# Eight cores, a two-layer model: the linear-attention chunk loop laid out anew, and softmax attention's value products two steps behind with one eviction a window

### What is the reference?

```
# layer 0, per chunk of 128 tokens, 16 heads of 64, features m = 64
qp = relu(q @ proj); kp = relu(k @ proj)
aw = (qp @ kp.T) * tril
out = (qp @ kv_state + aw @ v) / (qp @ k_state + aw.sum(-1) + 1e-6)
kv_state += kp.T @ v;  k_state += kp.sum(0)
x = x + out @ Wout.T + where(selected, gelu(xn @ w_block), xn)
# layer 1
xn = layernorm(x)
attn = softmax(q @ k.T / 8 + rel_bias) @ v          # 16 heads, 2048 x 2048
ffn = shared SwiGLU + 4 of 16 experts, picked by sigmoid(xn @ router_w.T) in groups
x = x + attn + ffn
```

### Which lines change?

The chunk loop: scores in two groups of eight heads with one masking instruction each; the state is accumulated in PSUM by TensorE over all chunks and copied to bf16 by ScalarE, in two buffers, so that VectorE's additions go away; the sums of the keys' features are computed ahead of the loop by VectorE and put into the state's column by GpSimd; `ffn` and `out` get a bank for each half; the router's product has the 16 columns of weights as its stationary side and is transposed back (`lgt`); the inverse square root is a power on GpSimd in place of Ln and Exp on ScalarE; the normalized row is written by ScalarE; the bf16 copy for layer 1 by GpSimd. The order of all programs is new. The last chunk's tail is mixed with the 32 units of `v1`, whose evictions stand ahead of the router's sigmoid in ScalarE's program. The loads of x1 for the residual now wait for the first head pair's projection too. In attention the value products come two steps behind the scores, the filler skips step 7 of a window, and one instruction evicts both heads' sums of a window.

```diff
         e.dma_start(out=cb16, in_=rep("corr_bias")).then_inc(cb_ld, 16)
@@ -314,6 +321,7 @@
             if hp == 0:
 
                 e.wait_ge(p_v1, 32)
+                e.wait_ge(p_kq, 8)
                 e.wait_ge(a_sig, 1)
                 for t in range(NT):
                     e.dma_start(out=yacc[:, t, :], in_=x1_r[t]).then_inc(ya_ld, 16)
...
+
+    def pool_l0(e):
+        def ax(t):
+            e.wait_ge(xt_ld[t % 3], 16 * (t // 3 + 1))
+            e.tensor_scalar(xt[t % 3], xt[t % 3], aP[:, t:t + 1], bP[:, t:t + 1], ALU.mult, ALU.add).then_inc(g_ax, 1)
+            e.wait_ge(g_ax, t + 1)
+            e.tensor_tensor(xt[t % 3], xt[t % 3], boutb, ALU.add).then_inc(g_c1, 1)
+
+        def kscol(t):
+            if t >= 2:
+                e.wait_ge(p_cx, 3 * (t - 2) + 3)
+            if t >= 3:
+                e.wait_ge(g_c1, min(t + 1, NT))
+                e.wait_ge(g_xb, 2 * (t - 3))
+                e.wait_ge(g_pw, t - 2)
+            elif t == 2:
+                e.wait_ge(g_c1, 2 + 1)
+            for h2 in range(2):
+                r = slice(h2 * 64, h2 * 64 + 64)
+                e.tensor_copy(kvbf[t % 2][r].rearrange("p (i h w) -> p i h w", h=2, w=VW)[:, :, h2, 64],
+                              ksall[r, t - 1, :]).then_inc(g_ks, 1)
+                e.wait_ge(g_ks, 2 * (t - 1) + h2 + 1)
+
+        def xb(t):
+            for hf in range(2):
+                e.wait_ge(a_xf, 2 * t + hf + 1)
+                if hf == 0:
+                    e.wait_ge(p_ff, 2 * t + 2)
+                e.tensor_copy(xnT[:, 4 * hf:4 * hf + 4, t * 128:(t + 1) * 128],
+                              x1Tf[hf].rearrange("p (c q) -> p c q", c=4)).then_inc(g_xb, 1)
+
+        def pw(t):
+            e.wait_ge(d_s1, t + 1)
+            e.tensor_tensor(r10, va1[:, 0:1], mh1, ALU.pow).then_inc(g_pw, 1)
+
+        e.wait_ge(p_f, 32)
+        e.wait_ge(p_qk, 64)
+        for b in range(2):
+            e.memset(kvbf[b], 0.0).then_inc(g_z, 1)
+        e.memset(mh1, -0.5).then_inc(g_z, 1)
+        e.wait_ge(g_z, 3)
+        e.wait_ge(d_ks, NT - 1)
+        kscol(1)
+        e.wait_ge(bt_ld, 32)
+        e.wait_ge(d_ab, 2)
+        ax(0)
+        for t in range(NT + 2):
+            if t + 1 < NT:
+                ax(t + 1)
+            if 1 <= t < NT - 1:
+                kscol(t + 1)
+            if 2 <= t:
+                xb(t - 2)
+            if 1 <= t <= NT:
+                pw(t - 1)
+            if t == 11:
+                e.wait_ge(p_kv, 10)
+                e.dma_start(out=wv1, in_=wv1_r).then_inc(wv1_ld, 16)
+            if t == 13:
+                e.wait_ge(p_kv, 12)
+                e.dma_start(out=wk00, in_=wk1_r[0]).then_inc(wk_ld[0], 16)
+                e.dma_start(out=wq00, in_=wq1_r[0]).then_inc(wq_ld[0], 16)
...
+        def kv(t):
+            e.wait_ge(a_kn, t + 1)
+            if t:
+                e.wait_ge(a_kv, 2 * t)
+            for i in range(NP):
+                for h2 in range(2):
+                    hd = 2 * i + h2
+                    k = e.matmul(bank(3)[h2 * 64:h2 * 64 + 64, i * 64:(i + 1) * 64], kpn_r(t)[:, i, h2 * 64:h2 * 64 + 64],
+                                 v65[:, t, hd * VW:hd * VW + 64], start=(t == 0 and i == 0), stop=True, skip_group_check=True)
             k.then_inc(p_kv, 1)
...
         def ffn(t, hf):
-            take(own7, (a_g, 2 * t + hf + 1))
+            if t >= 2:
+                e.wait_ge(d_c3, 2 * (t - 2) + hf + 1)
+            if t == 1:
+                e.wait_ge(a_g, hf + 1)
+                k = e.matmul(bank(4 + hf), xnT[:, ci, t * 128:(t + 1) * 128], wblk[:, ci, hf * 512:(hf + 1) * 512],
...
+                k = e.transpose(bank(7)[:, c4 * 128:(c4 + 1) * 128], xn1f[:, ci * 128:(ci + 1) * 128], ident_f32[:])
             k.then_inc(p_xt, 1)
 
         def lg(t):
-            take(own5, (d_lg, t + 1))
             e.wait_ge(a_xf, 2 * t + 2)
             for ci in range(8):
-                k = e.matmul(bank(5)[:, 0:16], x1Tf[ci // 4][:, (ci % 4) * 128:(ci % 4 + 1) * 128], rwf[:, ci * 16:(ci + 1) * 16],
+                k = e.matmul(bank(7)[0:16, 0:128], rwf[:, ci * 16:(ci + 1) * 16], x1Tf[ci // 4][:, (ci % 4) * 128:(ci % 4 + 1) * 128],
                              start=(ci == 0), stop=(ci == 7))
             k.then_inc(p_lg, 1)
+
+        def lgt(t):
+            e.wait_ge(a_lg, t + 1)
+            e.transpose(bank(7)[:, 0:16], lgs[0:16, 0:128], ident_f32[0:16, 0:16]).then_inc(p_lt, 1)
+
+        def v1u(n):
+            t, hf = n // 2, n % 2
...
+        def v1u(n):
+            t, hf = n // 2, n % 2
+            if n == 0:
+                e.wait_ge(wv1_ld, 16)
+                e.wait_ge(d_mk, 2 * NT)
+                e.wait_ge(d_nm, 3 * NT)
+                e.wait_ge(a_kv, 2 * (NT - 1))
+            if n >= 4:
+                e.wait_ge(a_v1, n - 3)
+            e.wait_ge(g_xb, 2 * t + 2)
+            for ci in range(8):
+                k = e.matmul(bank(n % 4), xnT[:, ci, t * 128:(t + 1) * 128], wv1[:, ci, hf * 512:(hf + 1) * 512],
+                             start=(ci == 0), stop=(ci == 7))
...
-        for s in range(512 + 1):
+        for s in range(512 + 2):
             hp = s // 64
             if s + 1 < 512:
                 qk(s + 1)
-            if s >= 1:
-                av(s - 1)
+            if s >= 2:
+                av(s - 2)
             if s < 512 and hp + 1 < NP:
 
 
                 q = s % 16
-                if q == 7 and s >= 16:
+                if q == 8 and s >= 16:
                     e.wait_ge(d_ot, s // 16)
-                if q == 0 or q == 7:
-                    fill = kq(hp + 1, 2 * ((s % 64) // 16) + q // 7)
+                if q == 0 or q == 8:
+                    fill = kq(hp + 1, 2 * ((s % 64) // 16) + q // 8)
                     next(fill)
-                if q < 14:
+                if q == 9:
                     next(fill)
-            if s % 16 == 4 and s >= 16:
+                if q < 14 and q != 7:
+                    next(fill)
+            if s % 16 == 5 and s >= 16:
                 ot(s // 16 - 1)
...
+        def kvb(t):
+            if t == 0:
+                e.wait_ge(g_z, 2)
+            e.wait_ge(p_kv, t + 1)
+            if t:
+                e.wait_ge(p_cx, 3 * t)
             for h2 in range(2):
                 r = slice(h2 * 64, h2 * 64 + 64)
-                e.copy(kvbf[r].rearrange("p (i h w) -> p i h w", h=2, w=VW)[:, p0:p0 + n, h2, :],
-                       kv32[r].rearrange("p (i h w) -> p i h w", h=2, w=VW)[:, p0:p0 + n, h2, :]).then_inc(a_kv, 1)
+                e.copy(kvbf[(t + 1) % 2][r].rearrange("p (i h w) -> p i h w", h=2, w=VW)[:, :, h2, 0:64],
+                       bank(3)[r].rearrange("p (i w) -> p i w", w=64)).then_inc(a_kv, 1)
...
     def act_l1(e, a, prev):
         e.wait_ge(d_lg, NT)
         e.activation(spl.rearrange("p (c x) -> p c x", c=8), logit, AF.Sigmoid).then_inc(a_sig, 1)
-        e.wait_ge(p_cx, 48)
-        v1h = v1.rearrange("p t (h w) -> p t h w", w=VW)
-        for n in range(32):
-            t, hf = n // 2, n % 2
-            e.wait_ge(p_v1, n + 1)
-            e.copy(v1h[:, t, hf * 8:(hf + 1) * 8, 0:64], bank(n % 6).rearrange("p (h w) -> p h w", w=64)).then_inc(a_v1, 1)
         e.wait_ge(d_sel, 1)
...
+        for t in range(NT - 1):
+            d(e.tensor_reduce(ksall[:, t, :], kpT[:, :, t * 128:(t + 1) * 128], AX.X, ALU.add))
+            if t:
+                prev()
+                e.wait_ge(d_ks, t)
+                e.tensor_add(ksall[:, t, :], ksall[:, t, :], ksall[:, t - 1, :]).then_inc(d_ks, 1)
+            else:
+                prev()
+                e.tensor_copy(ksall[:, t, :], ksall[:, t, :]).then_inc(d_ks, 1)
...
+        def mask(t, g):
+            u = 2 * t + g
+            if t:
+                e.wait_ge(p_cx, 3 * t - 1 + g)
+            e.tensor_tensor(awm[g].rearrange("p (n q) -> p n q", q=128), ps[:, 0:1024].rearrange("p (n q) -> p n q", q=128),
+                            bc(tri3[:, 0:128], 1, 8), ALU.mult).then_inc(d_mk, 1)
...
         def newton(t):
-            e.wait_ge(a_r1, t + 1)
-            d(e.tensor_mul(n1, r10, r10))
-            prev()
-            d(e.tensor_mul(n1, n1, va1[:, 0:1]))
+            e.wait_ge(g_pw, t + 1)
+            d(e.tensor_scalar(n1, r10, r10, va1[:, 0:1], ALU.mult, ALU.mult))
             prev()
             d(e.tensor_scalar(n1, n1, -0.5, 1.5, ALU.mult, ALU.add))
             prev()
+            if t:
+                e.wait_ge(a_xn, t)
             d(e.tensor_mul(r1, r10, n1))
             prev()
-            if t:
-                e.wait_ge(p_xt, 2 * t)
-            else:
-                e.wait_ge(rel_st, 16)
-            e.tensor_scalar(xn1f, xt[t % 3], mv1[:, 0:1], r1, ALU.subtract, ALU.mult).then_inc(d_xf, 1)
+            e.tensor_scalar(nb1, mv1[:, 0:1], r1, -1.0, ALU.mult, ALU.mult).then_inc(d_r1, 1)
 
         def lgv(t):
-            e.wait_ge(p_lg, t + 1)
+            e.wait_ge(p_lt, t + 1)
...
             e.wait_ge(p_av, 16 * w + 16)
             if w >= 2:
```

(88 more changed lines are left out.)

233 lines of the change are left out of this document (77 added, 156 removed).

### What did one profiled run look like?

One profiled execution on the slowest core, in us unless ns is written; L12 is line 12 of the kernel. 1 busy time (PEld: TensorE's weight loads), 2 busy tenths in 40 slices (PEclk: granted clock), 3 DMA queues, 4 the chain that ended last, 5 costly groups with the idle time before them and its releaser, 6 DMA issues.

```text
span 2753.7 us, 31735 instructions; the slowest of 8 cores (2732.2 to 2753.7 us)
## 1 busy us (share of the span) xinstructions
PE 2182.3 (79%) x10626; PEld 937.3 (34%) x10626; DVE 1159.5 (42%) x2045; ACT 893.2 (32%) x1141; POOL 198.6 (7%) x181
## 2 busy tenths in 40 slices
PE   1699656565696888888888699999679769869889
PEld 0244333333441222222222144444334324324334
DVE  4570443444337666666666512213223213213223
ACT  1135333333334777777777511010110110100110
POOL 0000211111006000000000100000000000000000
PEclk9999887778797999999999899999889989989999
DMA  7125110113034201110000163110232132242233
GB/s 171 33 41 83 40 39 32 35 36 69 31 68 139 46 1 38 38 38 16 23 31 1 22 94 54 24 31 1 44 49 31 31 62 31 31 61 31 31 54 123
DMA packets 99355, 127.37 MB, mean 46 GB/s; under 512 B 21888, under 2 KB 71680, under 8 KB 99072
## 3 DMA queue, kind: packets, MB, share of 16 engines
q0 software_dynamic: 82192, 63.19, 15.9%
q1 hardware_dynamic: 17008, 62.16, 6.5%
HBM read 171.47 MB, written 17.05 MB: 68 GB/s over the span
## 4 chain that ended last, share of the span: by engine, by line
PE 65%; ACT 13%; issue 8%; DVE 8%; DMA 6%; POOL 1%; DVEq 0%; ACTq 0%; SPq 0%; POOLq 0%
PE ps L705 25%; PE ps L717 12%; ACT arena L866 10%; PE ps L632 5%; PE ps L425 4%; DMA arena<-up_w 4%; PE ps L534 3%; PE ps L525 3%; PE ps L621 3%; PE ps L402 2%; PE ps L607 2%; PE ps L655 2%; PE ps L551 2%; DVE arena L1178 2%; DVE arena L1147 1%
## 5 line engine op out<-in xcount | busy, mean ns | idle before, releaser
L705 PE MATMUL ps<-arena 128*128 128x512 bf16 x3072 | 692.1, 389 | 158.1 <-DMA arena<-up_w 144.0
L866 ACT ACTIVATE arena<-ps 128x1024 bf16<-128x1024 f32 x512 | 518.0, 1024 | 209.8 <-PE ps L621 196.0
L705 PEld LDWEIGHTS ps<-arena 128*128 128x128 bf16 x3072 | 306.1, 100 | 542.9 <-issue 198.6
L1178 DVE TENSOR_TENSOR arena<-arena 128x1024 bf16<-128x1024 bf16 x512 | 375.5, 740 | 235.9 <-ACT arena L866 234.9
L783 ACT ACTIVATE arena<-ps 128x512 bf16<-128x512 f32 x192 | 114.7, 597 | 991.0 <-PE ps L705 991.0
L632 PE MATMUL ps<-arena 128*65 128x512 bf16 x1024 | 331.0, 406 | 109.3 <-DVE arena L1147 58.9
L717 PE MATMUL ps<-arena 128*128 128x512 bf16 x1536 | 332.5, 379 | 0.0
L1202 DVE TENSOR_TENSOR arena<-arena,ps 128x512 bf16<-128x512 bf16 x128 | 88.0, 688 | 458.3 <-PE ps L705 458.3
L621 PE MATMUL ps<-arena 64*128 64x512 bf16 x1024 | 209.5, 406 | 11.4 <-DVE arena L1139 8.4
L1215 DVE TENSOR_TENSOR arena<-arena,ps 128x512 f32<-128x512 f32 x192 | 132.0, 688 | 197.4 <-PE ps L717 197.4
L717 PEld LDWEIGHTS ps<-arena 128*128 128x128 bf16 x1536 | 150.3, 98 | 181.2
(11 more groups left out here) (138 smaller groups left out, 1586.9 us busy)
## 6 DMA issues: line engine op xcount, KB each, us to landing
arena<-x SPq DMA_DIRECT2D x32, 512.0 KB, 4.0
arena<-erel_d SPq DMA_DIRECT2D x16, 992.0 KB, 8.9
x_d<-arena SPq DMA_DIRECT2D x16, 512.0 KB, 2.6
arena<-x_d SPq DMA_DIRECT2D x16, 512.0 KB, 13.9
arena<-cmb_d POOLq DMA_DIRECT2D x16, 512.0 KB, 5.1
arena<-gate_w POOLq DMA_DIRECT2D x16, 512.0 KB, 7.7
arena<-up_w POOLq DMA_DIRECT2D x16, 512.0 KB, 9.5
arena<-down_w POOLq DMA_DIRECT2D x16, 512.0 KB, 11.1
```

The lines of the kernel that those rows point to most:

```text
L705: m = e.matmul(bank(2 * (i % 3) + which), w[:, ci, (k % 2) * 128:(k % 2 + 1) * 128], xnT[:, ci, tb * 512:(tb + 1) * 512], start=(ci == 0), ...
L866: e.activation(attn[s % 4], ps[:, (s % 2) * 1024:(s % 2) * 1024 + 1024], AF.Exp).then_inc(a_ex, 1)
L1178: e.tensor_tensor(av_, av_, est[hp % 2][:, :, f0:f0 + 512], ALU.mult).then_inc(d_bm, 1)
```

### How long did it take before?

| | before |
|---|---|
| time, median of 3 | 2759.53 us (2759.28 to 2762.72) |
| profiled execution, span of its slowest core | 2753.7 us (cores 2732.2 to 2753.7) |
| mean granted TensorE clock | 0.909 on that core |
| PE, DVE, ACT, POOL busy | 2182.3, 1159.5, 893.2, 198.6 us |
| chunk loop, first `ffn` product to last | 285.7 to 722.6 us |
| softmax attention, first score product to last | 836.0 to 1563.9 us |

### What was predicted before the run?

The prediction took the chunk loop to be bound by hand-overs through shared PSUM banks, with no engine near full. It summed 2759.5 - 150 (loop) + 25 (between loop and attention) - 87 (attention) = 2548 us, range 2490 to 2610.

### What happened to the run time?

Run time went down by 9.3%.

The changed kernel takes 2504.4 us (2504.0 to 2505.7) where the kernel before takes 2759.5: ratio 0.9073, 95% interval 0.9055 to 0.9091. Executions in which the cores of one die ran at a lower clock throughout are left out of all numbers here.

A forecast was written before the change was run, and what follows sets the result against it.

The forecast's parts named there:

- The chunk loop was bound by hand-overs through shared PSUM banks: Chunk loop: no engine near full, hand-overs bind; a chunk goes from 30.4 to 19.5 us, 150 us less over 15 chunks.
- The router product was said to be halved: Chunk loop: the change halves the router product, which runs 3.57 us; PE work falls to about 15 us a chunk.
- The choice of experts would lie bare: Between loop and attention: some 33 us lie bare with PE idle; mixing v1 and early weight loads give about 20 back.
- The later x1 load would delay the first windows by 10 us: Start of attention: the later x1 load delays GpSimd's additions and the first windows by 10 us, within the net 25 lost.
- Attention would go from 22.6 to 19.8 us a window: Attention: two steps of slack cover most of the exps' standstill; 2.8 us less a window, 87 us over 31 windows.
- The way to the other side: Whole kernel: in-order circle keeps chunks at 30 us, attention gains nothing, expert choice costs 35 us: 2795 us; slower given 0.03.

### Why was the prediction right, and where its sizes were off?

The forecast was a kernel some 212 us faster: 150 less from the chunk loop, 87 less from attention, 25 more between them, 10 of which were a delay of attention's first windows. Measured were 255 us. By the two traces the chunk loop gave 179.1, attention with its first windows 95.7 where 87 less 10 had been expected, and the stretch between them cost 20.6 where 15 had been.

*The chunk loop was bound by hand-overs through shared PSUM banks.* Right as to the waits, and this is the main cause of the outcome: TensorE stood idle for 167 us of the old loop (437 less 269.7 busy), and 143 of them were three waits for a bank, the first two until ScalarE, the third until VectorE had read it:

```profile
PE ps L551 <- ACT arena L809: 68.8, 12, 6.0
PE ps L544 <- ACT arena L814: 47.2, 11, 4.4
PE ps L525 <- DVE arena L1002: 27.3, 14, 1.9
```

L551 is the router product, L544 the f32 transposes, L525 a half of `ffn`. The banks alone were not the whole of it: what stood ahead of the reader in its program made the waits long. With one line of ScalarE's program moved and the banks untouched, the first of the three fell from 68.8 to 23.1 us. The gain was mis-sized: 19.5 us a chunk and 150 us in all were expected, 15.24 us and 179.1 us were measured. TensorE's idle time fell from 167 to 52 us (258 less 205.6), and its busy time by 64 us, while it issued more products (1890 against 1760). The second number is the clock: the granted share rose from 0.78 to 0.93, and the forecast had no term for it.

Two things lowered the clock, and no run divides the 64 us between them. One is a stop. With the new kernel's banks shared again, the router product in its new form took 3.1 to 3.6 us in nine of the 13 chunks in which it stood behind a stop of 1.30 us; without that stop it took 1.92 in all. The other is the old form of the router product, 16 f32 products that stream 16 columns: with it in the new kernel, without a stop right ahead of it, the half of `ffn` behind it took 3.2 to 3.5 us in seven of 13 chunks and 1.90 in the others; with the new form it took 1.90 in all. So a stop of TensorE was often paid twice, once as the stop and once more in the products behind it, but the 3.2 us of the old kernel's `ffn` half behind its router product can't be put down to the stop of 5.7 us alone.

*What in the change did it.* Moving one line of ScalarE's program in the kernel before, so that the transposed keys are copied ahead of the state, gave 62 us by itself. Sharing the banks again in the changed kernel cost 49 us of its loop (60 us in all). Taking Ln, Exp and their table loads off ScalarE gave about 5 us on top of the moved line. The form of the router product is worth nothing in the sum in the changed kernel; in the old one no run changed it. These were measured on two different bases and don't have to add up; together they leave some 60 of the loop's 179 us that no run divides among the state kept in PSUM, the merged masking and the rest of the new order.

*The router product was said to be halved.* Wrong. The 3.57 us in the trace before was read as its work; it was its work at 1.2 GHz. At 2.4 GHz the old form takes 1.91 us and the new one 1.92. So TensorE's expected saving had the wrong source, though PE's busy time did fall, from 18.2 to 13.5 us a chunk where 15 had been estimated. VectorE's fell from 12.4 to 9.9, where it was said to stay near 12.

*The choice of experts would lie bare.* Right: TensorE waits 35.8 us for it (33 expected), since the sigmoid stands behind the last eviction of `v1`. The stretch from loop to attention grew by 20.6 us; 15 had been expected of it, besides 10 for the first windows. (The terms named for it, 33 us laid bare and about 20 given back, make 13.)

*The later x1 load would delay the first windows by 10 us.* Right in size. From the first score product to the third window's transposes the kernel before needed 98.0 us and the changed one 97.1, where steady windows (22.2 and 19.05 us for 16 steps) would have taken 72 for the 52 steps and 63 for the 53: 26 us of delay became 34. The 8 us more match the stop that the forecast's reason leads to: the load ends later against the start of attention, GpSimd's 16 additions start later (29.5 us into attention in place of 14.8), and VectorE, which needs the first few of them, stops for 8.34 us, where the kernel before has no such wait; no run put the load back alone. What was not foreseen is the larger part, which both kernels have: while GpSimd's additions of 2.79 us run, VectorE's products slow down. In the changed kernel's timeline of VectorE:

```profile
714.32 2.74 DVE L1278 TENSOR_TENSOR arena<-arena 128x512 f32<-128x512 f32 x1 [8.34 <-POOL arena L366]
...
720.39 18.66 DVE L1292 TENSOR_TENSOR arena<-arena 128x1024 bf16<-128x1024 bf16 x7
738.97 0.74 DVE L1249 TENSOR_SCALAR arena<-ps,small 128x512 bf16<-128x512 f32 x1
```

The products of L1292 take 2.67 us each there and 0.69 once GpSimd is done. The kernel before has the same, five in 13.36 us:

```profile
851.50 13.36 DVE L1178 TENSOR_TENSOR arena<-arena 128x1024 bf16<-128x1024 bf16 x5 [0.40 <-ACT arena L866]
```

*Attention would go from 22.6 to 19.8 us a window.* Right in kind, the gain a little larger. The mean over 25 windows, by the starts of their transposes (933.95 to 1489.26 us and 772.61 to 1248.89 us), went from 22.2 to 19.05 us, 79 us, and the last head pair, whose windows carry no filler, gave 16 more. With attention's part undone in the changed kernel 88 us came back; with only the single eviction undone, 10. So the step of slack, with the filler's new places (no run parts the two), does it: ahead of the first value products of a window TensorE had waited 1.62 us, then ran at a granted clock of 0.72 over 6 us, and the exps stood for 2.42 and 0.92 us; with a step of slack the wait is 1.00, the clock stays at full, and the exps stand for 1.11. The wait in the kernel before, and the stretch that holds this start:

```profile
1017.31 0.85 PE L632 MATMUL ps<-arena 128*65 128x512 bf16 x2 [1.62 <-DVE arena L1147]
```

```profile
1015.00:1021.00 6.00, 4.38 (x15) 0.94 (x13) 3.07 (x5) 2.22 (x3) 0.00 (x0) 0.72 0.00 0
```

Over attention past its first windows the clock went from 0.96 to 1.00. The single eviction takes 1.21 us where the pair took 1.28.

*The way to the other side*, a new circle of the in-order engines that keeps the chunk at 30 us and attention as it was, did not come about: the longest regular waits in the new chunk are 0.83 and 0.73 us.

### What carries over to other kernels?

Where an in-order engine stands between two chains, look at what is queued ahead of the instruction that others wait for: one line moved gave a third of this loop's gain, more than all table loads together. Before you price an instruction from a row, look at the clock it ran at: here 16 products took 3.57 us or 1.93. A stop of TensorE cost its own length and, in many chunks, up to 1.6 us more in the products right behind it; in attention a step of slack between producer and consumer shortened the stop and kept the clock. Look at the product itself too, since one that streams few columns could lower the clock without a stop. Beside GpSimd work on SBUF, price VectorE's operations with two SBUF operands at GpSimd's pace.

### What did the runs show of the hardware that was not expected?

TensorE's clock fell without a stop. With the router product's old form, 16 f32 products that stream 16 columns behind weights of 128, TensorE was busy 4.00 of 4.00 us in the stretch that holds the end of one of them and the `ffn` half behind it, at a granted clock of 0.58. In the stretches of the changed kernel with that form:

```profile
454.00:458.00 4.00, 4.00 (x19) 1.95 (x19) 1.27 (x7) 1.36 (x2) 0.00 (x0) 0.58 0.09 18
458.00:466.00 8.00, 7.06 (x57) 3.46 (x53) 6.90 (x9) 2.56 (x4) 4.91 (x5) 1.00 0.17 59
```

The half of `ffn` behind such a product took 3.2 to 3.5 us in place of 1.90, in seven of 13 chunks. In one of them TensorE's only wait in the 10 us before the product was one of 0.83 us, and nearly every steady chunk of the changed kernel has such a wait too; there, with the form that streams 128 columns, the half took 1.90 us in all 13. Behind a stop of 1.30 us, with the banks shared, products of the new form ran at the lower clock as well. The two levels seen are 2.4 and 1.2 GHz.

That short stops cost clock is also told in the Trainium skill, "TensorE: Matmul & The Clock Gate", section "A second HAM failure mode: psum-queue depth-cycling": in a kernel that goes through PSUM banks, frequent small idle gaps between groups of products make the clock go back and forth. The traces agree: the products behind the stops of 1.30 us went back and forth between 1.91 and 3.1 to 3.6 us. The 0.78 granted over the loop of the kernel before fits it too, though the router product's old form has a share in it that is not known.

VectorE's product of two bf16 operands in SBUF went from 0.69 to 2.67 us beside GpSimd's f32 additions of 2.79 us, while its operation with one operand in PSUM stayed at 0.74. The Trainium skill, "SBUF — State Buffer", section "Who interferes with whom", says that a VectorE instruction with two SBUF inputs contends with a GpSimd instruction that reads SBUF, and one with at most one SBUF input, outside VectorE's 2-port modes, does not. Both rows agree.
